# Exponentials from maxima spread by DMA, and a loop over blocks written out

## What was changed

The exponents are no longer a matmul. Each half block's running maxima (8 rows of 512) are stored to DRAM, and for each 128 tokens one DMA loads them back spread over all 128 partitions (128 x 8 x 128 values, 512 KB). GpSimd adds the mask, and ScalarE takes exp(a - max) head by head, with the sum's other part a as the bias of each partition. That part comes as 8 more columns (RW from 72 to 104) of the transposed factors. With this, AL, MX, mhl and hm32 go, VectorE's split of a and of the maxima into high and low parts goes, and so does its mask of each unit. The state matmuls write to the bank of the values, not that of the scores, and those of unit 0 stand in tile 1. The exponentials of a unit stand ahead of the tile's tanh on ScalarE. On every engine the loop over blocks two to four is written out.

```diff
-MASKED = -1e4
-RW = 72
+MASKED = 1e4
+RW = 104
...
# TensorE
             def unit_1(at, u):
...
-                pe.matmul(pick(at, u, A, ACC[0])[:], AL[:, toks(j)], MX[:, g * HG:(g + 1) * HG, :], start=True, stop=True)\
-                    .then_inc(pe_unit.sem, 1)
...
                 if u:
-                    wait(pe, vec_unit, at, u - 1, "update")
+                    wait(pe, vec_unit, at, u - 1, "before")
+                if u % 2 and u >= 3:
+                    wait(pe, vec_hoT, at, u // 2 - 1, "lo")
...
             def unit_3(at, u):
-                wait(pe, vec_unit, at, u, "before")
+                wait(pe, vec_unit, at, u, "heads")
...
-                    mm = pe.matmul(pick(at, u, B, ACC[1])[h * DQ:(h + 1) * DQ, 0:VS], ...
+                    mm = pe.matmul(pick(at, u, A, ACC[0])[h * DQ:(h + 1) * DQ, 0:VS], ...
...
-                        fill[u, 2] = [(unit_3, u)]
+                        fill[u, 2] = [(unit_3, u)] if u else []
+                    fill[1, 0].insert(0, (unit_3, 0))
...
# every engine
-            with pe.Fori(1, BATCH) as b:
+            for b in range(1, BATCH):
...
# ScalarE
             def exps(at):
                 wait(act, vec_rows, at, 0, "bound")
-                for r in range(0, RW, 32):
+                for r in range(0, 96, 32):
                     act.activation(rwe[r:r + H, :], rows(at)[3][r:r + H, :], ACT.Exp).then_inc(act_gates.sem, 1)
+                act.activation(rwe[96:96 + H, :], rows(at)[2], ACT.Copy).then_inc(act_gates.sem, 1)
+
+            def store_max(at):
+                wait(act, vec_rows, at, 0, "max")
+                act.dma_start(max_rows.rearrange("j h n -> h j n"), mx[:, 1:].rearrange("h (j n) -> h j n", j=NB))\
+                    .then_inc(st_max, 16)
+
+            def load_max(at, j):
+                if j == 0:
+                    act.wait_ge(st_max, at[0] * (HALVES * 16) + (at[1] * 16 + 16))
+                elif j >= 2:
+                    wait(act, act_unit, at, 2 * j - 3, "exp")
+                act.dma_start(mq[:, j % 2, :, :], max_rows[j].unsqueeze(0).to_broadcast([P, H, P]))\
+                    .then_inc(ld_max[j % 2], 16)
...
                 v(at, 1)
+                store_max(at)
                 v(at, 2)
                 exps(at)
+                for j in range(2):
+                    load_max(at, j)
...
             def unit(at, u):
-                wait(act, vec_unit, at, u, "masked")
+                j, g = u // G, u % G
+                wait(act, pool_mq, at, j)
                 if u == 0:
                     wait(act, pe_gates, at, 0, "factors")
-                act.activation(pick(at, u, ex, ex2)[:, :, :], pick(at, u, ar, ar2)[:, :, :], ACT.Exp).then_inc(act_unit.sem, 1)
+                    wait(act, vec_rows, at, 0, "factors")
+                ahead = 2 if here(at, FIRST) else 1
+                if u >= ahead:
+                    wait(act, vec_unit, at, u - ahead, "weights")
+                c = j * RW + 96 + g * HG
+                for h in range(HG):
+                    ins = act.activation(pick(at, u, ex, ex2)[:, h, :], mq[:, j % 2, g * HG + h, :], ACT.Exp,
+                                         bias=rn[:, c + h:c + h + 1], scale=-1.0)
+                ins.then_inc(act_unit.sem, 1)
...
-                    tanh(MLP, mb, t, stage)
                     if stage and t < UNITS:
                         unit(at, t)
+                        if t in (1, 3):
+                            load_max(at, t // 2 + 2)
+                    tanh(MLP, mb, t, stage)
...
# VectorE
-                row(at, "a_hi", dve.tensor_copy(ah(at), a_))
-                row(at, "a_lo", dve.tensor_tensor(AL[96:96 + H, :], a_, ah(at).bitcast(f32), ALU.subtract))
...
-                row(at, "m_hi", dve.tensor_scalar(mhl[0:H, :].bitcast(f32r), mx[:, 1:], -1.0, None, ALU.mult))
-                row(at, "m_lo", dve.scalar_tensor_tensor(mhl[32:32 + H, :], mx[:, 1:], -1.0, mhl[0:H, :],
-                                                         ALU.mult, ALU.subtract))
...
-            def unit_1(at, u):
-                wait(dve, pe_unit, at, u, "exponents")
...
-                dve.tensor_tensor(pick(at, u, ar, ar2)[:, :, :],
-                                  pick(at, u, A, ACC[0])[:].rearrange("p (h n) -> p h n", h=HG),
-                                  maskd[:].unsqueeze(1).to_broadcast([P, HG, P]), ALU.min)\
-                    .then_inc(vec_unit.sem, 1)
...
# GpSimd
-            def mx_(at, j):
...
-                pool.tensor_tensor(MX[0:n, :, :], mhl[0:n, j * P:(j + 1) * P].unsqueeze(1).to_broadcast([n, H, P]),
-                                   hm32[0:n, 0:H].unsqueeze(2).to_broadcast([n, H, P]), ALU.mult)\
-                    .then_inc(pool_mx.sem, 1)
+            def mq_(at, j):
+                pool.wait_ge(ld_max[j % 2], max_loaded(at, j))
+                pool.tensor_tensor(mq[:, j % 2, :, :], mq[:, j % 2, :, :], maskd[:].unsqueeze(1).to_broadcast([P, H, P]),
+                                   ALU.add).then_inc(pool_mq.sem, 1)
...
                 if stage and not here(at, SECOND):
-                    mx_(at, 0)
+                    mq_(at, 0)
+                    mq_(at, 1)
...
-                        if t in (1, 3, 5):
-                            mx_(at, t // 2 + 1)
+                        if t in (2, 4):
+                            mq_(at, t // 2 + 1)
```

More of the change, by code:

```diff
@@ L166, in program @@
         vo_parts = nc.dram_tensor("vo_parts", (2, 2, P, KT * D), f32, kind="Internal").ap()
+        max_rows = nc.dram_tensor("max_rows", (NB, H, P), f32, kind="Internal").ap()
         qk_parts = nc.dram_tensor("qk_parts", (4, NB, P, G * P), f32, kind="Internal").ap()
@@ L209, in program @@
         kvc = sb("kvc", [P, G, VS])
-        MX = sb("MX", [P, H, P], f32r)
-        AL = sb("AL", [P, TOK], f32r)
-        mhl = sb("mhl", [P, TOK])
+        mq = sb("mq", [P, 2, H, P])
         mx = sb("mx", [H, 1 + TOK])
@@ L233, in program @@
         bdm = sb("bdm", [P, HG])
-        hm32 = sb("hm32", [P, 32])
         rep = sb("rep", [H, H, DQ])
@@ L254, in gts @@
             return hm[0:4 * H, :] if here(at, SECOND) else ar[0:4 * H, :, :].rearrange("p a b -> p (a b)")
-        def ah(at):
-            flat = (hr if here(at, SECOND) else hn)[0:H, :, :].rearrange("p a b -> p (a b)")
-            return flat[:, 0:TOK].bitcast(f32r)
         def qn(at, i):
@@ L327, in program @@
         look_vec = sem("look_vec")
+        st_max = sem("st_max")
+        ld_max = [sem(f"ld_max{i}") for i in range(2)]
         st_x1 = sem("st_x1")
@@ L348, in program @@
         pe_o = Steps(sem("pe_o"), NB, ["done"])
-        pe_unit = FirstAhead(sem("pe_unit"), UNITS, ["exponents", "scores", "values", "state"], 2, credit=1)
+        pe_unit = FirstAhead(sem("pe_unit"), UNITS, ["scores", "values", "state"], 1, credit=1)
         pe_hoT = Steps(sem("pe_hoT"), NB, ["done"])
@@ L353, in program @@
         pe_xT = Steps(sem("pe_xT"), NB, ["done"], ahead=NB)
-        act_gates = Steps(sem("act_gates"), 1, ["logits", "tanh_i", "tanh_f", "exp", "log", "f_rows", "a_hi", "exps0", "exps1", "exps"])
+        act_gates = Steps(sem("act_gates"), 1, ["logits", "tanh_i", "tanh_f", "exp", "log", "f_rows", "exps0", "exps1", "exps2", "exps"])
         act_qk = Steps(sem("act_qk"), NB, ["q", "k"])
@@ L363, in program @@
         act_xT = Steps(sem("act_xT"), NB, ["hi"], ahead=NB)
-        ROWS = ["natural", "summed", "scaled", "biased", "m0", "g0", "cum", "a", "a_hi", "a_lo", "max", "m_hi", "m_lo",
-                "inter", "keys", "bound", "carry", "factors"]
+        ROWS = ["natural", "summed", "scaled", "biased", "m0", "g0", "cum", "a", "max", "inter", "keys", "bound", "carry", "factors"]
         vec_rows = Steps(sem("vec_rows"), 1, ROWS)
@@ L369, in program @@
         vec_qkT = Steps(sem("vec_qkT"), NB, ["lo"], credit=-NB)
-        vec_unit = FirstAhead(sem("vec_unit"), UNITS, ["masked", "weights", "before", "heads", "update", "state"], 1)
+        vec_unit = Steps(sem("vec_unit"), UNITS, ["weights", "before", "heads", "update", "state"])
         vec_norm = Steps(sem("vec_norm"), NB, ["size", "floor", "inverse", "divided", "squares", "sums", "mean", "scaled", "gated"])
@@ L381, in program @@
         vec_out = Steps(sem("vec_out"), NB, ["done"], credit=1)
-        pool_mx = Steps(sem("pool_mx"), NB, ["done"], credit=1)
+        pool_mq = Steps(sem("pool_mq"), NB, ["done"])
         act_qbd = Steps(sem("act_qbd"), UNITS, ["h0", "h1", "h2", "h3"])
@@ L402, in program @@
         GHO = Tiles(tile_sems, NF, BATCH * HALVES * (NM - NF))
-        POOL_CONSTS = 14
+        POOL_CONSTS = 9
         IDENT_DONE = 3
@@ L414, in looks @@
         def looks(at):
-            return here(at, TAIL) or not isinstance(at[0], int)
+            return here(at, TAIL) or not isinstance(at[0], int) or at[0] >= 1
         def look_kind(at):
@@ L479, in ho_bank @@
         def ho_bank(at, i):
-            return A if not here(at, FIRST) else UB if i < NB - 1 else GB
```

(100 more changed lines are left out.)

## What the kernel has to compute

```python
def _mlstm_parallel(q, k, v, i_pre, f_pre):        # 8 heads, q and k of width 32, v of width 64
    logfg = jax.nn.log_sigmoid(f_pre)
    Fcum = jnp.cumsum(logfg, axis=-1)
    Dmat = Fcum[..., :, None] - Fcum[..., None, :] + i_pre[..., None, :]
    causal = jnp.tril(jnp.ones((S, S), dtype=bool))
    Dmat = jnp.where(causal, Dmat, -jnp.inf)
    m = jnp.max(Dmat, axis=-1, keepdims=True)
    Smat = jnp.exp(Dmat - m)
    qk = jnp.einsum('bhsd,bhtd->bhst', q, k) / jnp.sqrt(jnp.float32(dqk))
    C = qk * Smat
    n = jnp.maximum(jnp.abs(jnp.sum(C, axis=-1, keepdims=True)), jnp.exp(-m))
    h = jnp.einsum('bhst,bhtd->bhsd', C / n, v)
    return h
...
x = x + attn(xn) + ffn(xn)                         # xn: layernorm of x
```

## Baseline

| what | value |
|---|---|
| time, median of 3 runs | 2454.16 us (2453.58 to 2456.21) |
| the profiled execution, its own time | 2458.68 us |
| the profiled execution, its span | 2456.9 us |
| mean granted TensorE clock | 0.994 of full speed |
| instructions | 33428 |
| TensorE (PE) busy | 2397.4 us, 98% |
| VectorE (DVE) busy | 1264.5 us, 51% |
| ScalarE (ACT) busy | 855.6 us, 35% |
| GpSimd (POOL) busy | 609.0 us, 25% |
| moved by DMA | 545.17 MB, mean 222 GB/s |

### Its profile

The page is one execution under the profiler, slowest core; times in us unless marked ns, Lnnn a source line. Parts: engine busy times, 40 slices in busy tenths (PEclk is TensorE's granted clock), DMA queues, the critical chain, the costliest instruction groups (busy, mean ns, idle before and its releaser), DMA issues. The chain is left out here.

```text
span 2456.9 us, 33428 instructions
## 1 busy us (share of the span) xinstructions
PE 2397.4 (98%) x11488; PEld 1951.4 (79%) x11488; DVE 1264.5 (51%) x2233; ACT 855.6 (35%) x1459; POOL 609.0 (25%) x499
## 2 busy tenths in 40 slices
PE   7999999999999999999999999999999999999998
PEld 5678778788887887888787888888888888888887
DVE  6777546765773675577467657743122222222222
ACT  5433244354353435444434534454111111111111
POOL 2346423221321322232032223222111111111111
PEclk9899999999999999999999999999999999999999
DMA  5166575475566648556555755675867867867865
GB/s 211 48 215 235 214 274 182 169 275 193 185 209 222 202 164 286 185 189 216 204 190 187 276 184 176 238 259 206 294 240 272 286 236 255 302 239 250 294 218 199
DMA packets 179141, 545.17 MB, mean 222 GB/s; under 512 B 17392, under 2 KB 74736, under 8 KB 143760
## 3 DMA queue, kind: packets, MB, share of 16 engines
q1 hardware_dynamic: 158400, 518.50, 60.3%
q10 hardware_dynamic: 20560, 24.39, 3.0%
HBM read 439.41 MB, written 102.37 MB: 221 GB/s over the span
## 5 line engine op out<-in xcount | busy, mean ns | idle before, releaser
L795 PE MATMUL gate_bank<-act_hi,gud 128*128 128x512 f32 x1728 | 574.7, 393 | 2.6 <-DVE th L1656 2.6
L795 PE MATMUL up_bank<-act_hi,gud 128*128 128x512 f32 x1728 | 571.7, 392 | 0.0
L2158 POOL TENSOR_TENSOR hidden_lo<-hm,hidden_hi 128x512 fp32r<-128x512 f32 x216 | 282.0, 1306 | 1121.6 <-ACT hidden_hi L1189 1121.6
L1005 PE MATMUL acc<-gud,hidden_hi 128*128 128x512 f32 x1728 | 438.9, 396 | 0.9 <-ACT hidden_hi L1189 0.9
L1656 DVE SCALAR_TENSOR_TENSOR th<-th,gate_bank 128x512 f32<-128x512 f32 x216 | 147.9, 685 | 515.7 <-ACT th L1184 515.6
L795 PEld LDWEIGHTS gate_bank<-act_hi,gud 128*128 128x128 f32 x1728 | 324.4, 188 | 75.0 <-DVE th L1656 4.5
L1189 ACT ACTIVATE hidden_hi<-hm 128x512 fp32r<-128x512 f32 x216 | 135.9, 629 | 708.4 <-PE acc L1008 696.7
L795 PEld LDWEIGHTS up_bank<-act_hi,gud 128*128 128x128 f32 x1728 | 324.6, 188 | 65.7
L1005 PEld LDWEIGHTS acc<-gud,hidden_hi 128*128 128x128 f32 x1728 | 321.1, 189 | 68.7 <-issue 4.1
L795 PE MATMUL gate_bank<-act_lo,gud 128*128 128x512 f32 x864 | 336.8, 390 | 0.0
L795 PE MATMUL up_bank<-act_lo,gud 128*128 128x512 f32 x864 | 336.2, 389 | 0.0
(11 more groups left out here) (331 smaller groups left out, 2911.1 us busy)
## 6 DMA issues: line engine op xcount, KB each, us to landing
gud<-mlp_parts SPq DMA_DIRECT2D x112, 1024.0 KB, 5.0
gud<-ghost_parts SPq DMA_DIRECT2D x88, 1024.0 KB, 5.2
gud<-mlp_parts SPq DMA_DIRECT2D x112, 512.0 KB, 3.8
gud<-ghost_parts SPq DMA_DIRECT2D x88, 512.0 KB, 4.1
stack<-qk_parts SPq DMA_DIRECT2D x336, 64.0 KB, 2.0
ghost_parts<-look_w SPq DMA_DIRECT2D x35, 512.0 KB, 3.6
mlp_parts<-gud SPq DMA_DIRECT2D x16, 1024.0 KB, 3.9
vo_w_hi<-vo_parts SPq DMA_DIRECT2D x13, 1024.0 KB, 7.3
```

The lines of the kernel that those rows point to most:

```text
L795: mm = pe.matmul(dst, l[a], r[c], start=first and k == 0 and n == 0, stop=last and k == len(lhs) - 1 and n == 2)
L1005: pe.matmul(ACC[i][:], HH[0][:, toks(i)], W3[:, z, 2, n, :], start=t == 0 and n == 0, stop=False)
L2158: pool.tensor_tensor(HH[1][:], hm[:], HH[0][:].bitcast(f32), ALU.subtract).then_inc(of.low.sem, 1)
```

## Expected

TensorE, busy for 98% of the span, was taken to set the time. Gains and costs of 11.5 + 2 + 4.2 + 10 + 2 - 2 = 28 us gave 2426 us, between 2412 and 2442 us.

## On the chip

Change in run time: -0.22%.

| | before | after |
|---|---|---|
| time, median of 18 runs each, taken together | 2455.36 us (2450.30 to 2458.70) | 2450.39 us (2447.46 to 2452.61) |
| span of the profiled execution | 2456.9 us | 2449.2 us |
| TensorE busy, matmuls | 2397.4 us, 11488 | 2381.4 us, 11424 |
| VectorE busy | 1264.5 us | 1200.7 us |
| ScalarE busy | 855.6 us | 893.6 us |

The ratio of after to before is 0.9978, with a 95% interval of 0.9971 to 0.9984. The kernel became faster, but by 5 us and not by 28. TensorE still sets the time, and 64 matmuls are gone as foreseen.

What follows compares the result with a forecast made beforehand.

Steps and rivals of the forecast that it cites:

- 2.6 us were forecast: Second half block: about 2 us from the removed matmuls and 0.6 us from freed waits for the decayed sum.
- One matmul of 512 columns costs 0.24 us of the stream: TensorE's stream: removing one matmul per unit saves 11.5 us in the looped blocks, about 2 us in the second half block.
- The written-out loop gives 10 us: Two loop returns: straight code removes 6.5 us of TensorE idle time and 3.7 us of lowered clock, together 10 us.
- The state matmuls of unit 0, moved to the next tile, free 4.2 us: Unit 0's waits for the decayed sum vanish: 3.6 us in the looped blocks, 0.6 us in the second half block.
- The first half block gains 2 us: First half block: eight fewer matmuls and masks, four short exponentials for one long; an estimated 2 us gained.
- The longer work of ScalarE and GpSimd hides, but for 2 us at unit 0: Added loads of maxima, GpSimd and ScalarE work hide in idle time, except 2 us given back at unit 0.
- The way to slower: Late maxima at unit 0 delay the tanh; TensorE stops in seven half blocks, 49 us, 2475 us; chance of slower 0.07.

## Review

### Why the prediction was wrong

The forecast was 28 us less (2454 to 2426 us, range 2412 to 2442). Measured were 5 us less, 2450.39 us, outside the range.

**The main cause of the small gain is a new wait on TensorE for the weighted scores, worth 22 to 23 us.** The change puts a unit's four exponentials ahead of the MLP tile's tanh on ScalarE, and leaves VectorE's order: the gated product, which needs the tanh, and then the weighted scores, which need only the exponentials. In tiles 3, 5 and 7 of each half block, where ScalarE comes late out of its look-ups of the ghost MLP's weights, TensorE therefore stood for 1.24, 1.38 and 0.48 us. These waits add up to 19.1 us, and none of them was there before. The changed kernel took 2450.4 us. With nothing but VectorE's two operations exchanged, it took 2427.4 us; with nothing but the tanh put back ahead of the exponentials, 2436.1 us. That 2427.4 us lies so close to the forecast is in part luck: the first half block came out some 5 us worse than forecast in that kernel's profiled execution, and this was made up for by 2 us at unit 0 that were never paid and by a second half block 4.3 us shorter than before, where 2.6 us were forecast.

How it was before, from the timeline of the kernel before in the same tile:

```profile
402.51 0.69 DVE L1838 TENSOR_TENSOR ar<-bank_a,maskd 128x512 f32<-128x512 f32 x1 [1.67 <-PE bank_a L866]
...
403.00 0.58 ACT L1184 ACTIVATE th<-gate_bank 128x512 f32<-128x512 f32 x1
...
403.47 0.63 ACT L1424 ACTIVATE ex<-ar 128x512 f32<-128x512 f32 x1
403.61 0.69 DVE L1656 SCALAR_TENSOR_TENSOR th<-th,gate_bank 128x512 f32<-128x512 f32 x1 [0.40 <-ACT th L1184]
...
404.22 0.69 DVE L1846 TENSOR_TENSOR ct<-bank_b,ex 128x512 f32<-128x512 f32 x1
...
405.51 0.60 PE L889 MATMUL bank_b<-kv,qT 128*128 128x260 f32 x2
```

The weighted scores ended at 404.91, TensorE wanted them at 405.51: a slack of 0.60 us. The change took 0.23 us of that by removing the matmul ahead. And it put into the chain ahead of the tanh all four exponentials, 1.27 us long together, and the 0.46 us from their end to the tanh's start, in which the issue of a DMA stands (0.33 us). That is 1.96 us against a slack of 0.60 us and leaves 1.36 us; the trace has a wait of 1.24 us, and TensorE's next start is 1.39 us later than in a running stream.

Point by point:

- *One matmul of 512 columns costs 0.24 us of the stream, 13.5 us in 56 of the 64 units, and some more in the other eight.* Right, but for the other eight. With every one of the 64 done twice the kernel before took 13.3 us more, 0.21 us each on the mean; in the first half block the second copy added nothing to the profiled execution (159.60 us for 159.97 us).
- *The written-out loop gives 10 us.* Right. With the loop alone written out, the kernel before took 10.3 us less. The stops of 3.33 and 3.21 us at the returns are gone, and with them the granted clocks of 0.58 and 0.50, the lower level of 1.2 GHz for nearly all of those 4 us; behind the same seams it is now 1.00, the level of 2.4 GHz, and TensorE doesn't stop at the seam. The half clock was priced a little low: behind the second return it did not end with the 4 us counted, for the 4 us after them were granted 0.78.
- *The state matmuls of unit 0, moved to the next tile, free 4.2 us.* Right in the looped blocks: the 3.6 us of idle time before them fell to 0. In the second half block they did not: there the state matmuls, which now need VectorE's heads, wait for them twice, for 1.11 and 1.25 us, where two waits of 0.52 and 0.35 us stood before.
- *The first half block gains 2 us.* Wrong in sign. From the start to the first value matmul of the second half block the profiled execution took 159.97 us before and 164.20 us after, 4.2 us more (162.74 us with VectorE's two operations exchanged, an edit that does not touch this part). In the trace, TensorE's waits for weighted scores grow there from 2.1 to 3.8 us, and five waits for the heads, of 0.23 to 0.99 us, stand where there were two of 0.52 us for the decayed sum. But 2.8 of the 4.2 us come behind the start of the last unit's value matmuls (48.1 us before, 51.0 us after), where TensorE ran at the lower clock for 10.3 us (granted 0.50) in place of 6.8 us. No run isolates this part, and its cause stays open. The second half block then takes 2.8 us less (163.7 us for 166.5 us).
- *The longer work of ScalarE and GpSimd hides, but for 2 us at unit 0.* **This is the step that failed.** The argument was that those engines are idle for most of the span (ScalarE 35% busy). It is an average. In tiles 3, 5 and 7 ScalarE goes from one look-up straight to the next, and what counts there is how late the tanh comes, and what stands behind it on VectorE. The cost was 22 to 23 us in place of 2 us. The diff showed both orders; following one tile through them with the durations of the trace would have shown that the chain grows by more than its slack.
- *The way to slower: maxima that come late and hold up unit 0.* It did not come about. No wait of ScalarE for the masked maxima shows in the trace; the loads land in 6.1 us (median). The rival named the right chain, exponentials ahead of the tanh, but looked for its trigger in the DMA instead of in ScalarE's own order.

The accounting of one half block of blocks two to four closes within 0.2 us. With straight code and the old exponents it took 209.6 us (1048.2 us for five). Less eight matmuls at 0.23 us, and less 0.6 us of waits for the state matmuls and the 0.16 us lost in restarting, makes 207.0 us; with the weighted scores first it took 207.0 us (1034.8 us for five). Two items that nearly cancel are left out of this: a wait of 0.5 us for ScalarE's output va is gone, and one of 0.3 us for weighted scores is left. Adding the three waits, 3.1 us, and three restarts of 0.16 us makes 210.6 us; the change has 210.4 us (1052.0 us for five).

The Trainium skill, "Advanced Engine Details and Errata", section "The Read-Write Bubble", tells that on ScalarE and VectorE the memory latency shows between instructions, and advises large tiles. The trace agrees with the advice: four exponentials of 128 columns took 1.27 us, one of 512 columns 0.63 us. The four also read a bias for each partition, which the one did not, and no run separates the two. They come with the spread maxima, as the bias of each head is a column of its own.

### What to carry to other kernels

An engine that is idle for 65% of the span can still be the last link in a particular tile: before calling added work hidden, follow one tile through the orders of all engines, with durations, and count the slack of its last link (0.60 us here). When an operation's inputs become ready earlier than before, move the operation up on its own engine too: exchanging two operations on VectorE was worth 22 to 23 us, more than four times the whole change. And when a change has two independent parts, price each by itself: here the simple one carried all of the gain (10.3 us) and hid a loss of 5 to 6.5 us in the other.

### What the runs showed of the hardware that was not expected

- A return of the loop stops TensorE for 3.2 to 3.3 us, with no wait that the profile names, and its clock is at half for most of the next 4 us (granted 0.58 and 0.50). Writing out the loop, with its two returns, gave 10.3 us in all. What the engine does in that time the profile doesn't tell. The Trainium skill, "Advanced Engine Details and Errata", section "Control Flow Timing", has about 51 ns for a branch and about 108 ns for one with a comparison; the measured stop is some thirty times the larger of them, and the measurement decides.
- Straight code in place of the loop's six half blocks brought no stops of its own: the gate matmuls have 0.0 us of idle time before them, and in these blocks the profile lists no idle time of TensorE without a named releaser.
- The wait lines understate a stop of the matmul stream by 0.16 us each (0.39 us of a matmul's duration against 0.23 us of spacing): with 17.3 us of listed waits gone the time fell by 22 to 23 us, and this explains 2 to 3 us of the rest. The remaining 2 to 3 us are not shown to come from the waits.
